# Attention in a ViT block with routed experts: Exp per head with bias and row sum, probabilities scaled ahead of their transposes, V stationary

## What was changed

q and k are each scaled by 64^-0.25 as they leave PSUM. ScalarE takes Exp straight from the scores in PSUM, once per head, with the negated maximum as bias, and writes the row sum beside it. VectorE scales the probabilities by the reciprocal sum, then they are transposed. The context product has `v` stationary (64 columns) and the transposed probabilities moving, two heads of a pair in the two column halves of the array, so that the context comes out transposed; its separate transposes and its division are gone, and `ctx_ps` has two buffers. The score bank is free for the next unit only after Exp. The orders of work on the engines change:

```diff
-                    act.activation(qk[...], ps[...], ACT.Copy)
+                    act.activation(qk[...], ps[...], ACT.Copy, scale=DH ** -0.25)
...
             def exp(g, u):
                 no, buf = unit_of(g, u)
-                act.wait_ge(diff_ready, no + 1)
-                act.activation(prob[0:g.n, buf, :, 0:g.n], prob[0:g.n, buf, :, 0:g.n], ACT.Exp,
-                               scale=DH ** -0.5).then_inc(exp_ready, 1)
+                act.wait_ge(max_ready, no + 1)
+                if due(no - 1):
+                    act.wait_ge(prob_turned, no - 1)
+                for c in range(UH):
+                    e, j = divmod(c, 2)
+                    op = act.activation(prob[0:g.n, buf, c, 0:g.n], score_ps[0:g.n, e, j * GROUP:j * GROUP + g.n],
+                                        ACT.Exp, bias=nmax[0:g.n, buf, c:c + 1],
+                                        accum_out=esum[0:g.n, buf, c:c + 1])
+                op.then_inc(exp_ready, 1)
...  ScalarE, iteration
-                if d.live:
-                    turn_ctx(d, 2)
                 if g.live:
                     turn_prob(g, 0)
                     exp(g, 1)
-                    turn_ctx(g, 0)
+                    keep_ctx(g, 0)
+                    exp(g, 2)
                     turn_prob(g, 1)
-                    exp(g, 2)
                 if b.live:
                     read_fill(b, 0)
+                if g.live:
+                    keep_ctx(g, 1)
                 if d.live:
                     turn_z(d)
                 if b.live:
                     read_fill(b, 1)
                 if g.live:
-                    turn_ctx(g, 1)
                     turn_prob(g, 2)
                 if b.live:
+                    exp(b, 0)
                     read_fill(b, 2)
-                    exp(b, 0)
+                if g.live:
+                    keep_ctx(g, 2)
...  VectorE
-            def scores_less_max(g, u):
+            def largest(g, u):
                 dve.tensor_reduce(nmax[...], scores_view(g.n), AX.X, ALU.max, negate=True)
-                dve.tensor_tensor(prob_view(prob, buf, g.n), scores_view(g.n), nmax[...], ALU.add)
-            def context(g, u):
-                dve.wait_ge(av_done, no + 1)
-                dve.reciprocal(rsum[0:g.n, :].unsqueeze(2), both[:, :, DH:DH + 1])
-                dve.tensor_tensor(cx[0:g.n, buf, :, :], both[:, :, 0:DH], rsum[...], ALU.mult)
+            def normalise(g, u):
+                dve.wait_ge(exp_ready, no + 1)
+                dve.reciprocal(rsum[0:g.n, buf, :], esum[0:g.n, buf, :])
+                dve.tensor_tensor(prob[0:g.n, buf, :, 0:g.n], prob[0:g.n, buf, :, 0:g.n], rsum[...], ALU.mult)
...  VectorE, iteration
                 if g.live:
-                    scores_less_max(g, 1)
+                    largest(g, 1)
                 if d.live:
                     residual(d)
                 if g.live:
-                    context(g, 0)
+                    normalise(g, 1)
+                    largest(g, 2)
                 if d.live:
                     norm_z(d)
                 if a.live:
                     embed_stats(a)
                 if g.live:
-                    scores_less_max(g, 2)
+                    normalise(g, 2)
                 if a.live:
                     embed_norm(a)
-                if g.live:
-                    context(g, 1)
-                if a.live:
                     centre(a)
...
+                if b.live:
+                    largest(b, 0)
                 if d.live:
                     choose(d)
                 if b.live:
-                    scores_less_max(b, 0)
-                if g.live:
-                    context(g, 2)
+                    normalise(b, 0)
                 if d.live:
                     slots(d)
                     gates(d)
...  TensorE
             def scores(g, u):
-                    pe.wait_ge(diff_ready, no)
+                    pe.wait_ge(exp_ready, no)
...
             def attend(g, u):
-                if due(no):
-                    pe.wait_ge(ctx_t_ready, no)
-                for c in range(UH):
-                    e, j = divmod(c, 2)
-                    at = 2 * j + e
-                    mm = pe.matmul(ctx_ps[0:g.n, at * (DH + 1):(at + 1) * (DH + 1)], prob_t[0:g.n, buf, c, 0:g.n],
-                                   v[0:g.n, g.par, UH * u + at, :], start=True, stop=True)
+                if due(no - 1):
+                    pe.wait_ge(ctx_t_ready, no - 1)
+                for j in range(2):
+                    for e in range(2):
+                        at = buf * 256 + j * GROUP
+                        mm = pe.matmul(ctx_ps[DH * e:DH * e + DH, at:at + g.n], v[0:g.n, g.par, UH * u + 2 * j + e, :],
+                                       prob_t[0:g.n, buf, 2 * e + j, 0:g.n], start=True, stop=True)
                 mm.then_inc(av_done, 1)
-
-            def turn_ctx(g, u):
-                pe.wait_ge(ctx_ready, no + 1)
-                for j in range(2):
-                    mm = pe.transpose(ctx_ps[:, at:at + g.n], cx[0:g.n, buf, 2 * j:2 * j + 2, :], ident[0:g.n, 0:g.n])
-                mm.then_inc(ctx_turned, 1)
...  TensorE, iteration
-                if d.live:
-                    turn_ctx(d, 2)
...
                 if g.live:
                     attend(g, 0)
+                    scores(g, 2)
                 if a.live and at != -1:
                     embed(a)
                 if g.live:
-                    scores(g, 2)
-                    turn_ctx(g, 0)
                     turn_prob(g, 1)
...
                 if g.live:
-                    turn_ctx(g, 1)
                     turn_prob(g, 2)
```

More of the change, by code:

```diff
@@ L173, in vit_block @@
         qk = sb("qk", [P, 2, UNITS, UH, GROUP])
-        v = sb("v", [P, 2, HEADS, DH + 1])
+        v = sb("v", [P, 2, HEADS, DH])
         nmax = sb("nmax", [P, 2, UH])
@@ L177, in vit_block @@
         prob_t = sb("prob_t", [P, 2, UH, GROUP])
-        rsum = sb("rsum", [P, UH])
-        cx = sb("cx", [P, 2, UH, DH])
+        esum = sb("esum", [P, 2, UH])
+        rsum = sb("rsum", [P, 2, UH])
         cx_t = sb("cx_t", [P, 2, PK, GROUP])
@@ L248, in vit_block @@
         score_done, prob_turned, av_done = sem("score_done"), sem("prob_turned"), sem("av_done")
-        ctx_turned, proj_done, z_turned = sem("ctx_turned"), sem("proj_done"), sem("z_turned")
+        proj_done, z_turned = sem("proj_done"), sem("z_turned")
         logits_done, rank_done, count_done = sem("logits_done"), sem("rank_done"), sem("count_done")
@@ L262, in vit_block @@
         st2_ready, mv2_ready, xc_ready = sem("st2_ready"), sem("mv2_ready"), sem("xc_ready")
-        max_ready, diff_ready, rsum_ready, ctx_ready = (
-            sem(s) for s in ("max_ready", "diff_ready", "rsum_ready", "ctx_ready"))
+        max_ready, rsum_ready, norm_ready = (sem(s) for s in ("max_ready", "rsum_ready", "norm_ready"))
         h2_ready, st4_ready, mv4_ready, z_ready = (
@@ L304, in unit_of, with ctx_view @@
             return UNITS * g.no + u, (g.par + u) % 2
+        def ctx_view(buf, n):
+            return ctx_ps[:, buf * 256:buf * 256 + 2 * GROUP].rearrange("p (c t) -> p c t", c=2)[:, :, 0:n]
         def scores_view(n):
@@ L578, in read_fill @@
                                    ps[:, 0:UH * GROUP].rearrange("p (c t) -> p c t", c=UH)[:, :, 0:b.n],
-                                   ACT.Copy).then_inc(fill_read, 1)
+                                   ACT.Copy, scale=DH ** -0.25).then_inc(fill_read, 1)
                 else:
@@ L601, in turn_prob, with keep_ctx @@
                                ACT.Copy).then_inc(prob_t_ready, 1)
-            def turn_ctx(g, u):
-                no, _ = unit_of(g, u)
-                act.wait_ge(ctx_turned, no + 1)
+            def keep_ctx(g, u):
+                no, buf = unit_of(g, u)
+                act.wait_ge(av_done, no + 1)
                 if due(g.no - 1):
                     act.wait_ge(proj_done, g.no - 1)
-                act.activation(cx_t[:, g.par, 2 * u:2 * u + 2, 0:g.n],
-                               ctx_ps[:, UH * (DH + 1):UH * (DH + 1) + 2 * GROUP]
-                               .rearrange("p (c t) -> p c t", c=2)[:, :, 0:g.n], ACT.Copy).then_inc(ctx_t_ready, 1)
+                act.activation(cx_t[:, g.par, 2 * u:2 * u + 2, 0:g.n], ctx_view(buf, g.n),
+                               ACT.Copy).then_inc(ctx_t_ready, 1)
             def turn_z(d):
@@ L701, in _ @@
         def _(dve):
-            dve.memset(v[:, :, :, DH:DH + 1], 1.0).then_inc(const, 1)
             dve.memset(zt_b[DB:KB, :], 0.0).then_inc(const, 1)
@@ L757, in scores_less_max @@
                                   ALU.max, negate=True).then_inc(max_ready, 1)
[L758 to L763, removed]
-            def context(g, u):
+            def normalise(g, u):
                 no, buf = unit_of(g, u)
-                both = ctx_ps[0:g.n, 0:UH * (DH + 1)].rearrange("p (c t) -> p c t", c=UH)
-                dve.wait_ge(av_done, no + 1)
```

(30 more changed lines are left out.)

## What the kernel has to compute

```python
xn = layernorm(h) * ln_gamma + ln_beta
q, k, v = split(einsum('btc,oc->bto', xn, w_qkv))       # 12 heads of 64
dots = einsum('bhtd,bhsd->bhts', q, k) * 64 ** -0.5
dots = where(frame[:, None] >= frame[None, :], dots, -inf)   # frames of 64: 36 tokens lie in one
attn = softmax(dots, axis=-1)
h = h + einsum('bti,oi->bto', einsum('bhts,bhsd->bhtd', attn, v), w_out) + b_out
```

## The kernel as it stood

| | |
|---|---|
| median of 3 runs | 402.0 us (401.23, 402.0, 405.16) |
| span of the profiled execution | 399.5 us |
| PE busy | 317.6 us (80%) |
| DVE busy | 203.7 us (51%) |
| ACT busy | 172.1 us (43%) |
| POOL busy | 177.9 us (45%) |

### Its profile

How to read it: one execution, slowest core, us unless ns; L and a number is a source line. 1 busy time by engine, 2 the same in 40 slices (tenths; PEclk the granted TensorE clock), 3 DMA queues, 4 the chain that set the end, 5 groups by cost and what they waited for, 6 DMA issues and landing times. The chain is left out here.

```text
span 399.5 us, 8753 instructions
## 1 busy us (share of the span) xinstructions
PE 317.6 (80%) x2914; PEld 286.6 (72%) x2914; DVE 203.7 (51%) x620; ACT 172.1 (43%) x360; POOL 177.9 (45%) x278
## 2 busy tenths in 40 slices
PE   4449999999999999999972089897996979696900
PEld 3347998888978889888851069787886969696800
DVE  0376767878677787877674023322242232222306
ACT  1323633445344353444440074572756364636303
POOL 3280143351624426244244435664666465737520
PEclk9659999999999999999975579998999899999965
DMA  5950010101101081000000314674766475656565
GB/s 174 321 218 2 2 44 3 44 11 34 42 2 42 0 318 33 1 12 4 8 10 6 105 44 161 193 227 129 236 226 203 142 222 194 187 168 183 174 185 179
DMA packets 16830, 44.82 MB, mean 112 GB/s; under 512 B 3236, under 2 KB 8932, under 8 KB 16676
## 3 DMA queue, kind: packets, MB, share of 16 engines
q1 hardware_dynamic: 12836, 37.79, 27.7%
q0 software_dynamic: 3968, 6.70, 7.5%
HBM read 39.47 MB, written 5.01 MB: 111 GB/s over the span
## 5 line engine op out<-in xcount | busy, mean ns | idle before, releaser
L1220 PE MATMUL score_ps<-w_s,hid 128*128 128x192 f32 x384 | 71.1, 345 | 0.0
L1220 PEld LDWEIGHTS score_ps<-w_s,hid 128*128 128x128 f32 x384 | 67.2, 202 | 0.0
L550 POOL DMA_INDIRECT y_rows<-y,to_row x32 | 44.1, 1378 | 44.2 <-DVE y L956 33.0
L506 POOL DMA_INDIRECT slot_table<-pair,slot x22 | 24.0, 1091 | 73.1 <-DVE slot L872 62.9
L845 DVE TENSOR_TENSOR w_s<-stage,w_s 128x1536 f16<-128x1536 f32 x17 | 29.9, 1759 | 41.7 <-ACT w_s L622 41.7
L519 POOL DMA_INDIRECT zg<-z_rows,from_row x36 | 34.8, 967 | 20.1 <-POOL from_row L514 14.6
L995 PE MATMUL fill_ps<-xn,wqkv 128*128 128x108 f16 (+1 forms) x660 | 37.6, 214 | 2.9 <-DVE wqkv L899 2.9
L995 PE MATMUL fill_ps<-xt,w_s 128*128 128x256 f16 x320 | 39.0, 279 | 0.9 <-DVE xt L941 0.9
L686 ACT ACTIVATE hid<-fill_ps,w_s 128x256 f32<-128x256 f32 x64 | 26.8, 474 | 27.3 <-PE fill_ps L995 27.2
L995 PEld LDWEIGHTS fill_ps<-xn,wqkv 128*128 128x128 f16 x660 | 35.3, 101 | 3.3 <-DVE wqkv L899 3.1
L622 ACT ACTIVATE w_s<-stage 128x768 f16<-128x768 f32 x34 | 28.5, 841 | 19.3 <-DMA stage<-in_w 19.2
(11 more groups left out here) (124 smaller groups left out, 608.0 us busy)
## 6 DMA issues: line engine op xcount, KB each, us to landing
stage<-in_w SPq DMA_DIRECT2D x18, 768.0 KB, 5.6
w_s<-in_w SPq DMA_DIRECT2D x18, 579.0 KB, 3.9
patch<-in_patches SPq DMA_DIRECT2D x10, 324.0 KB, 3.1
stage<-in_w_qkv SPq DMA_DIRECT2D x2, 768.0 KB, 11.8
b2all<-in_b SPq DMA_DIRECT2D x1, 1536.0 KB, 11.2
y_back<-y_rows SPq DMA_DIRECT2D x2, 486.0 KB
z_rows<-zs SPq DMA_DIRECT2D x10, 81.0 KB
stage<-in_w_qkv SPq DMA_DIRECT2D x2, 384.0 KB, 12.3
```

The costliest lines, as they stand in the source:

```text
L506: pool.indirect_dma_start(slot_table, bass.IndirectOffsetOnAxis(ap=slot[0:d.n, d.par, k:k + 1], axis=0), pair[0:d.n, d.par, k:k + 1], None ...
L550: pool.indirect_dma_start(y_rows, bass.IndirectOffsetOnAxis(ap=to_row[:, buf, t:t + 1], axis=0), y[:, buf, t, :], None).then_inc(scattered ...
L1220: mm = pe.matmul(score_ps[:, buf, t * D:(t + 1) * D], hid[:, buf, k, t * P:(t + 1) * P], w2_s[:, buf, k * D:(k + 1) * D], start=k == 0, st ...
```

## Timing with the edit

The edit cost 4.9% of the run time.

The changed kernel takes 422.4 us (median of 4 runs, 421.35 to 429.96), the kernel before 402.7 us (median of 4; it was 402.0 us over the three runs known beforehand): a ratio of 1.049, with a 95% interval of 1.042 to 1.056. The time rises by 19.7 us, where the prediction's sum had 1.6 us.

The account below looks back on a forecast made before the run. The prediction took TensorE and the VectorE-GpSimd chain to `chosen` as nearly tied bounds. It summed 402 + 3.6 - 2 = 403.6 us and predicted 403.5 us, range 394 to 411.

Parts of the forecast that it names:

- TensorE's saving does not reach the end: Over 33 units, dropped context transposes and faster context products save TensorE 8 to 18 us, of which little reaches the end.
- The next row maximum stands before the choice, 0.6 us a group: On VectorE, `largest` of the next group, 0.61 us, now stands between centring and the choice of experts.
- I give it only 0.2 us of shortening on the chain: VectorE's dropped context work partly lay in waits for GpSimd, so it shortens the chain to `chosen` by only 0.2 us.
- TensorE waits over 1 us: At the rank product `chosen` comes 0.4 us later per group, TensorE waits over 1 us, nine groups pay 3.6 us.
- The first and last groups give back about 2 us: In the first and last groups, where the chain to `chosen` is incomplete, about 2 us are won back.
- ScalarE has room for four Exp: The split Exp takes ScalarE about 1.0 us and more with row sums, against 0.56 us, and ScalarE can absorb it.
- the earlier second scores cover this: The split Exp's added time on ScalarE is only latency, hidden by second scores that come earlier; no term in the sum.
- The strongest way to the other side, 391 us,: If VectorE's dropped work offsets `largest`, TensorE sets the pace, saving 0.24 to 0.5 us per unit; faster by over 1%: 0.29.

## Review

### Why the prediction was wrong

The main cause of the measured loss: the change put work into the chain that leads from the projection through VectorE and GpSimd to `chosen`, the choice of experts, and took it off TensorE, which stood waiting at that chain's end. A round is counted here from one residual (VectorE's addition of the projection to `h`) to the next. From the residual to `chosen` it is 11.9 us on average instead of 10.7 us, TensorE waited 21.9 us for `chosen` over the kernel instead of 5.2 us, and where it waited its clock fell.

By the profiles, the changed kernel is 17.6 us late at the ninth residual, out of 20.4 us at the end. With TensorE given idle products in its waits, so that its clock did not fall there, the ninth residual came 7.7 us earlier: that is the clock's part. Of the rest, 6.4 us are the eight rounds at full clock (17.57 us each instead of 16.76 us) and 3.4 us the start of the pipeline. Leaving out the new scaling, with the two orders below put back, made such a round 17.1 us.

Two places in the engines' orders matter besides. Putting them back (the choice before the next group's row maximum, the copy of a fill before the next group's Exp), with all of the new arithmetic kept, brought the kernel from 422.4 to 412.8 us. Leaving out the scaling besides brought it to 407.0 us, against 401.7 us of the kernel before in the same series.

Point by point:

- **TensorE's saving does not reach the end.** Right in the main. Four context products take 0.59 us instead of 0.93 us and the context transposes of 0.41 us are gone. Between the first and the ninth residual TensorE works 5.4 us less and idles 16.4 us more. About 0.4 us a round does come through, behind `chosen`, so the round at full clock grew by 0.8 us where the chain grew by 1.2 us.
- **The next row maximum stands before the choice, 0.6 us a group.** Right as a mechanism: it takes 0.60 us in the timeline, and with the choice ahead of it the chain is 0.5 us shorter. It was wrong to judge it by VectorE alone. Put back there without ScalarE's order, the kernel took 438.5 us, since Exp then comes later and the copy behind it holds TensorE's last fill. With both put back the rounds at full clock still took 17.5 us, since what was won ahead of `chosen` was lost behind it, in part in TensorE's waits for the later Exp (1.5 us over eight rounds).
- **"I give it only 0.2 us of shortening on the chain", hence 0.4 us a group.** This is the term that failed: 0.6 us for the maximum less 0.2 us of shortening, where the chain grew by 1.2 us. Nothing of a shortening is left in it, and the new scaling lengthened it. Two things were not seen. The scaling reads two tensors in SBUF, and GpSimd's `ve` (the first, one-column step of a norm), 0.19 us by itself, took 0.60 us beside it and 0.19 us again when the scaling was left out; what it replaced read PSUM. And on TensorE the scores of unit 2 now go ahead of the embedding, so that VectorE's first step on the embedding, `lin`, comes 3.4 us behind the residual instead of 2.7 us. The Trainium skill, "SBUF — State Buffer", section "Who interferes with whom", says that a VectorE instruction with two SBUF inputs contends with a GpSimd instruction that reads SBUF, and that the port pair which they share is an exclusive lock; the trace agrees: `ve` began 0.05 us behind the scaling's start and ended 0.04 us behind its end.
- **TensorE waits over 1 us.** It waits 2.4 to 2.7 us, and the price of the lower clock was put at nothing in the sum, without a word on it, and measured 7.7 us up to the ninth residual: behind three of the eight waits between the first and the ninth residual, and twice at the start, the clock went to 1.2 GHz. Such a group took 19.0 to 19.3 us from one residual to the next, the others 17.4 to 17.7 us, and the mean of before was 16.8 us. With TensorE given idle work in its waits the stretches vanished there and the kernel took 418.1 us; it would have gained more if the same work had not stood in TensorE's way in the last groups, which took 27.9 us instead of 26.1 us.
- **The first and last groups give back about 2 us.** The other way round: the first residual starts at 57.5 us instead of 50.9 us and the last two groups add about 0.6 us. At the start the last fill stood 2.2 us behind the copy that stood behind Exp, in each of two iterations, and in both the clock fell. With both orders put back those waits are gone, but TensorE waits 0.80 and 0.90 us for Exp in their place, the clock fell once all the same, and the first residual stood at 54.45 us in the profiled execution.
- **ScalarE has room for four Exp.** In busy time it has, but a unit's Exp takes 1.45 us from first to last instruction, not 0.56 us and not the 1.0 us and more that were reckoned, as every one brings an accumulator read of 0.2 us. The score bank is held as long. That the earlier second scores cover this held in the rounds of the changed kernel, where TensorE never waited for Exp, but it misses what those scores push back, the embedding.
- **The strongest way to the other side, 391 us,** needed a chain that shortens as much as the maximum lengthens it. It did not shorten.

What stays open: with both orders back and no scaling the kernel is still 1.4% slower than before (interval 0.6% to 2.1%). By the profiles 2.4 us of that are at the start, where TensorE waits 0.83 to 0.93 us for Exp, and 0.35 us are in each of eight rounds, where `chosen` comes 0.34 us later behind a later embedding. Neither the embedding's place nor Exp's form was changed by itself. Nor is it known where the typical execution with both orders back gains its 9.6 us: the execution profiled took 418.8 us, and its rounds at full clock were no shorter. The slowing of GpSimd was seen in the trace and vanished with the scaling, but was not tried apart from the scaling's own 0.61 us. A further move of the scaling and of a row maximum within the same chain made it worse, 420.2 us.

### What to carry to other kernels

When an engine is busy nine tenths of the time but still waits half a microsecond a round, look for who ends that wait and count the change along that chain first: what is taken off the waiting engine is worth nothing, and what is added to the chain comes back every round, with a lower clock on top once the waits grow. An order of work that is fixed on several engines moves as one piece: VectorE's place moved alone cost 16 us here, ScalarE's alone gave no clear gain (424.7 us, runs from 414.9 to 430.2 us), and the pair together gained 10 us. A shorter chain into a wait can also just move the wait, so look at the whole round and not only at the wait that was aimed at. Before moving an elementwise operation from PSUM to SBUF, see what GpSimd does at that time.

### What the hardware showed that was not expected

- An Exp of 108 columns from PSUM with bias and row sum is two instructions, 0.35 us and 0.20 us, with starts 0.33 us apart; four take 1.45 us, against 0.56 us for one Exp of 432 columns in SBUF. A plain copy of 108 columns out of PSUM was 0.25 us before the change.
- `ve`, one column, took 0.60 us beside a VectorE `tensor_tensor` of 432 columns with both inputs in SBUF and 0.19 us without it.
- Products that alternate between the two column halves of the array, 64 columns stationary and 108 moving, took 0.59 us for four; with 108 stationary and 65 moving they took 0.89 to 0.93 us.
- TensorE's waits of 2.4 to 2.7 us brought its clock to half speed in some rounds and not in others of the same execution: it fell behind the wait of 2.70 us that ended at 143.32 us, and not behind the one of 2.70 us that ended at 108.06 us. A round with a fall took 1.4 to 1.9 us longer.
